# Riding feed-forward pieces moved one to two head slots later in an attention loop

## What was changed

Twelve of the feed-forward's pieces are given other slot numbers. Nothing is added or removed, and POOL's program is unchanged.

| piece | slot before | slot now |
|---|---|---|
| x_CEN of the input, DVE | 1 | 2 |
| x_SQ of it, ACT | 2 | 3 |
| x_SS of it, DVE | 4 | 4 |
| x_XN, DVE | 6 | 7 |
| turn of x_XN on PE, x_XT on ACT | 7 | 8 |
| D1Z and gelu, PE and ACT | 8 to 11 | 9 to 12 |
| D2, PE | 13 | 14 |
| x_R, DVE | 14 | 15 |
| turn of x_R, PE | 15 | 16 (next group's 0) |
| x_CEN of the output, DVE | 16 | 17 (1) |
| x_SQ of it, ACT | 17 | 18 (2) |
| x_SS of it, DVE | 18 | 20 (4) |
| x_HB, DVE | 21 | 22 (6) |

```diff
@@ DVE
-                    if k in (1, 16):
-                        i = k // 16
+                    if k in (2, 17):
+                        i = k // 17
...
-                    if k in (4, 18):
-                        i = k // 18
+                    if k in (4, 20):
+                        i = k // 20
...
-                    if k in (6, 21):
-                        i = k // 21
+                    if k in (7, 22):
+                        i = k // 22
...
-                    if k == 14:
+                    if k == 15:
@@ PE
-                    if k == 15:
+                    if k == 16:
                         pe.wait_ge(sem("x_r"), g + 1)
```

More of the change, by code:

```diff
@@ L1041, in feed_forward @@
                 def feed_forward(g, k):
-                    if k in (2, 17):
-                        i = k // 17
+                    if k in (3, 18):
+                        i = k // 18
                         act.wait_ge(sem(f"x_cen{i}"), g + 1)
                         nc.scalar.activation(fSQ[:, i], fCEN[:, i], ACT.Square, scale=HID ** -0.5).then_inc(sem(f"x_sq{i}"), 1)
-                    if k == 7:
+                    if k == 8:
                         act.wait_ge(sem("x_xt"), g + 1)
@@ L1049, in feed_forward @@
                                              scale=FW[:, L1:L1 + 1]).then_inc(sem("x_xt_sb"), 1)
-                    if 8 <= k <= 11:
-                        i = k - 8
+                    if 9 <= k <= 12:
+                        i = k - 9
                         act.wait_ge(sem("x_h"), 4 * g + i + 1)
@@ L1156, in feed_forward @@
                                start=True, stop=True).then_inc(sem("x_h"), 1)
-                    if k == 13:
+                    if k == 14:
                         pe.wait_ge(sem("x_g"), 4 * g + 4)
```

## What the kernel has to compute

```python
for l in range(L):
    f = jnp.fft.rfft(x, axis=1, norm='ortho')
    ...
    x = _ln(y + x, fln_w[l], fln_b[l])
    h = jax.nn.gelu(jnp.einsum('bsh,hf->bsf', x, d1_w[l]) + d1_b[l], approximate=False)
    h = jnp.einsum('bsf,fh->bsh', h, d2_w[l]) + d2_b[l]
    x = _ln(h + x, iln_w[l], iln_b[l])
...
qkt = jnp.einsum('bifh,bjfh->bijh', q, k)
attn = jax.nn.sigmoid(qkt * SCALE)
wv = jnp.einsum('bijh,bjfh->bifh', attn, v)
```

## Where the time went without the edit

| what | value |
|---|---|
| median of 3 runs | 1449.9 us (1448.33 to 1452.75) |
| profiled execution | 1449.41 us |
| its span | 1447.6 us |
| PE busy | 1216.8 us, 84% of the span |
| DVE busy | 970.2 us, 67% |
| ACT busy | 895.4 us, 62% |
| POOL busy | 569.1 us, 39% |
| granted TensorE clock, mean | 0.976 |

### One profiled run, no edit

How to read it: one execution, slowest core, us unless ns; L and a number is a source line. 1 busy time by engine, 2 the same in 40 slices (tenths; PEclk the granted TensorE clock), 3 DMA queues, 4 the chain that set the end, 5 groups by cost and what they waited for, 6 DMA issues and landing times. The chain is left out here.

```text
span 1447.6 us, 34415 instructions
## 1 busy us (share of the span) xinstructions
PE 1216.8 (84%) x12899; PEld 812.6 (56%) x12899; DVE 970.2 (67%) x1822; ACT 895.4 (62%) x1534; POOL 569.1 (39%) x612
## 2 busy tenths in 40 slices
PE   0141479977499999999999999998999999999998
PEld 0141464455277777777777777785444444444443
DVE  0179658944566667676677666665777778778774
ACT  2010017722277777777777777775778777777775
POOL 5778017941112222222222221112655655654653
PEclk9999989988699999999999999998999999999999
DMA  4621130011000000000000000000000000000000
GB/s 53 126 63 20 35 112 1 0 55 53 1 2 2 2 0 0 0 0 0 0 0 0 0 0 0 1 2 1 7 7 7 12 6 6 11 6 6 11 6 12
DMA packets 52782, 22.59 MB, mean 16 GB/s; under 512 B 35060, under 2 KB 50842, under 8 KB 52698
## 3 DMA queue, kind: packets, MB, share of 16 engines
q1 hardware_dynamic: 49525, 18.53, 5.7%
q0 software_dynamic: 3200, 3.28, 1.3%
HBM read 18.37 MB, written 3.43 MB: 15 GB/s over the span
## 5 line engine op out<-in xcount | busy, mean ns | idle before, releaser
L1474 ACT ACTIVATE m_G<-m_PH,B1S,SC 128x400 f32<-128x400 f32 x512 | 309.7, 690 | 69.9 <-PE m_PH L1517 69.9
L1060 ACT ACTIVATE a_AT<-a_PS,SC 100x800 f32<-100x800 f32 x256 | 237.4, 928 | 27.7 <-PE a_PS L1107 23.7
L888 DVE TENSOR_TENSOR a_TS<-a_PTT,a_TS 64x400 f16<-64x400 f32 x256 | 146.4, 572 | 83.2 <-ACT a_TS L1039 78.4
L1107 PE MATMUL a_PS<-a_TS,a_H 128*64 128x200 f16 (+1 forms) x2048 | 199.1, 250 | 0.0
L1107 PE MATMUL a_PS<-a_TS,a_L 128*64 128x200 f16 (+1 forms) x2048 | 198.8, 249 | 0.0
L1195 PE MATMUL a_PO<-a_AT,a_U 100*64 100x200 f32 x2048 | 196.1, 332 | 0.0
L1532 PE MATMUL m_PY<-m_G,W2S 128*64 128x400 f32 x1024 | 194.6, 502 | 0.0
L1039 ACT CAST a_TS<-a_PTT 64x400 f16<-64x400 f32 x256 | 124.3, 485 | 83.3 <-PE a_PTT L1107 79.1
L1516 PE MATMUL m_PH<-m_H,W1S 128*128 128x400 f16 x512 | 172.5, 337 | 0.0
L1436 POOL TENSOR_TENSOR m_ACC<-m_ACC,m_YW 128x400 f32<-128x400 f32 x112 | 116.7, 1042 | 142.0 <-DVE m_YW L1375 142.0
L1517 PE MATMUL m_PH<-m_L,W1S 128*128 128x400 f16 x512 | 171.8, 336 | 0.0
(11 more groups left out here) (227 smaller groups left out, 2305.7 us busy)
## 6 DMA issues: line engine op xcount, KB each, us to landing
T<-kernels_dram SPq DMA_DIRECT2D x32, 312.5 KB
out_dram<-m_OUT SPq DMA_DIRECT2D x16, 200.0 KB
Z<-in_L_tok_item_emb_dram,IDX POOLq DMA_INDIRECT x100, 3.3
W1N<-in_L_ffn_W_dram SPq DMA_DIRECT2D x2, 512.0 KB
POS<-in_L_tok_pos_emb_dram SPq DMA_DIRECT2D x2, 350.0 KB
W1R<-in_L_ffn_W_dram SPq DMA_DIRECT2D x1, 512.0 KB
W2S<-in_L_ffn_W_dram SPq DMA_DIRECT2D x1, 512.0 KB
D1Z<-in_L_tok_d_w_dram SPq DMA_DIRECT2D x2, 128.0 KB
```

Source lines behind the costliest of these rows:

```text
L888: nc.vector.tensor_tensor(ts[other, h % 2, :], PTT[own, 0:NC], ts[own, h % 2, :], ALU.subtract).then_inc(sem("a_tlow"), 1)
L1060: nc.scalar.activation(AT[k][:], PS[k % 2][0:S, :, 0:NC], ACT.Tanh, scale=SC[0:S, 0:1]).then_inc(sem("a_tanh"), 1)
L1107: last = nc.tensor.matmul(out[lo:hi], w[:, lo:hi], x, **flags)
L1474: nc.scalar.activation(G[e % 2][:, k, c, :], PH[i][:, 0:NC], ACT.Gelu, bias=B1S[:, e, c:c + 1], scale=SC[:, 2:3]).then_inc(sem("m_gelu"), 1)
```

## A guess before measuring

PE's stream and its waits for DVE's `query_low` were taken as the bound. Stretches of 8.77, 7.89, 6.46 and 15.38 gave 38.50 against 38.69 us, 2.5 over 13 groups, ends cancelling: 1449.9 to 1447.4, range 1438 to 1453.

## Timing with the edit

New time over old: 0.9961, so close to no change.

The changed kernel takes 1443.57 us (median of 9 runs, 1442.58 to 1445.95), the kernel before 1448.82 us (9 runs beside them). The ratio is 0.9961, with a 95% interval from 0.9951 to 0.9972: 5.3 us or 0.39% faster. I had forecast 1447.4 us from a kernel before at 1449.9, a gain of 2.5 us and too small to be told from none. I had put the most weight, 0.55, on a change under 0.3%; the measured one lies just beyond, on the faster side, which had 0.35, though its interval begins at 0.28%.

What follows compares the result with a forecast made beforehand.

Steps and rivals of the forecast that it cites:

- Slots 0 to 3: Query step of slot 0 to that of slot 4: 8.77 us instead of 9.10, a gain of 0.33.
- The boundary's wait: PE's 1.45 us idle before slot 2's query step: to go, mostly turned into a wait at slot 4.
- the wait at slot 4: PE's idle before slot 4's query step: to grow from 0.18 us to 0.4 or more.
- Slots 4 to 7: Query step of slot 4 to slot 7's third block of values: turn of x_XN leaves, 7.89 us instead of 8.73.
- Slots 7 to 10: Third block of values to slot 10's query step: x_XN held by POOL's write of X, 6.46 us instead of 5.28.
- two gaps: DVE gaps behind a copy that waited, 0.60 or 0.72 us each; 0.72 assumed, with 0.60 the group gains 0.24 more.
- Slots 10 to 15: Slot 10's query step to the next group's: turn of x_R goes, a D1Z product comes, 15.38 us instead of 15.58.
- The ends: Up to slot 10 of group 0, 0.68 us gained; in group 14, 0.5 to 1 us lost; both taken to cancel.
- The sum: Loop group of 38.50 us against 38.69: 0.19 less, 13 times, 2.5 us in all.
- x_XN first: Rival in slots 7 to 10: x_XN starts before X, which is held instead; group 38.02 us, kernel 1441; chance 0.18.
- No hold: Rival in slots 7 to 10: x_XN and X do not delay each other; group 37.59 us, kernel 1435.5; chance 0.12.
- ACT late: Rival: ACT's cast late for slot 3's `query_low`, against a reckoned margin of 0.35 us; with late turns 1452 to 1456, chance 0.15.

Runs made afterwards that it cites:

- e9: Kernel before with the output's x_CEN in slot 1, its x_SQ in slot 2 and its x_SS in slot 3; 1437.95 us, ratio 0.9925.
- e7: Changed kernel with x_HB back in slot 5 and the output's x_SS one slot earlier, in slot 3; 1432.62 us, ratio 0.9884.
- e4: Kernel before with only the output's x_CEN moved from slot 0 to 1, x_SQ from 1 to 2, x_SS from 2 to 4; 1448.62 us, ratio 0.9995.
- e8: Kernel before with the input's half in the previous group's slots 10, 13, 14, x_XN in 4, output's x_CEN, x_SQ, x_SS, x_HB in 1, 2, 4, 5; 1428.56 us.
- e1: Changed kernel with x_HB back in slot 5, everything else as changed; 1435.38 us, ratio 0.9906.
- e5: Changed kernel with POOL's write of X covering only four of a group's eight tiles, so X is incomplete; 1436.4 us, ratio 0.9911.
- e6: Kernel before with the output's x_CEN, x_SQ, x_SS in slots 1, 2, 4 and the input's x_CEN, x_SQ in 2, 3; 1444.52 us, ratio 0.9965.
- e2: Changed kernel with x_HB one slot further still, behind x_XN in slot 7; 1483.34 us, ratio 1.0255.

## Review

### Why the prediction was right, and where it was not

**Slots 0 to 3.** The stretch took 8.64, predicted 8.77. The boundary's wait is gone and the one at slot 4 grew, as said. DVE's chain from its first copy to the query step it frees took 8.42 (503.85 to 512.27), not 8.54. The term off is that of x_R: I charged 0.65, and the next instruction starts 0.55 behind it, which is 0.10 of the 0.12. That the wait at slot 4 would be 0.4 or more was wrong: 0.29.

```profile
504.57 0.63 DVE L919 SCALAR_TENSOR_TENSOR x_R<-x_PF,D2B,x_XT 128x400 f32<-128x400 f32 x1
505.12 0.41 DVE L857 TENSOR_REDUCE a_SUM<-X 100x4 f32 x1
```

**Slots 4 to 7.** 7.90, predicted 7.89.

**Slots 7 to 10.** The mechanism held: X was issued first, x_XN was held until 0.13 before X's end and lasted 1.46, PE idled before its turn, and X went back to 1.27. The sizes were too large: 1.46 where I had put about 1.6, 0.82 of idle where I had put about 1.1, and the stretch by 0.13, 6.33 instead of 6.46. x_XN came at V+1.36, as reckoned; but x_HB followed its copy by 0.61 (518.33 to 518.94), not by the 0.72 I had taken, so the write of X stood at V+1.00 rather than V+1.13. I had named as open whether two gaps are 0.60 or 0.72, which is 0.24 together, and that is just what the group gained over the sum (38.50 less 38.26). One of the two gaps, though, was not at the place I meant: the copies of slot 0 and of V, which had waited, kept their 0.72 (503.85 to 504.57, 520.81 to 521.53), and the second 0.1 was behind x_R. That the sum of the misses is just the 0.24 is luck.

That x_XN and X delay each other, and in which order, agrees with the Trainium skill, page "SBUF — State Buffer", section "Who interferes with whom": a DVE instruction with two SBUF inputs and a GpSimd instruction that reads SBUF contend, and whichever is issued first goes. Held for the whole recorded instruction, x_XN would have ended 0.13 later than it did, and in e9 would have been held by 0.11, where its duration of 0.68 shows no hold. Here the measurement decides; whether POOL is still at work in the last 0.13 of its row, no run shows.

**Slots 10 to 15.** 15.38, as predicted.

**The ends.** The head gained 0.53, where I had 0.68 (first cast to the query step of slot 10 in group 0: 389.04 to 410.08 before, 391.02 to 411.53 after). The tail, from slot 10 of group 13 to the end of the stage, lost 0.6, where I had 0.5 to 1: in group 14 DVE's centring waits for X and PE idles 0.81 before slot 10's query step.

```profile
943.31 0.42 DVE L857 TENSOR_REDUCE a_SUM<-X 100x4 f32<-100x256 f32 x1 [0.86 <-POOL X L1003]
```

```profile
946.05 0.36 PE L1107 MATMUL a_PTT<-a_H,AS 128*64 128x400 f16 x2 [0.81 <-DVE a_TS L888]
```

**The sum.** From slot 10 of group 0 to that of group 13 it takes 503.13 us before (410.08 to 913.21) and 497.60 after (411.53 to 909.13): 5.53 less, against 5.45 in the whole stage and 5.3 between the medians. Head and tail did cancel, to 0.1. The sum of the prediction had 2.5 for these 13 groups, and the difference of 3.0 is the two mis-sized gaps, 13 times 0.24. So the gain came out at twice the forecast, by two gaps of DVE of a tenth of a microsecond each.

One reading of the prediction was not right: the 28 waits of the earlier trace rows are not two in each of 14 groups but 15 long ones and 13 short ones, as groups 1 and 14 have no short one. The groups of the loop, on which the sum rests, have both.

**The rivals.** x_XN first (1441): not so, X led by 0.36 in the group shown, and x_XN was the one held in every group in which they met. No hold (1435.5): not in this kernel; e7, which makes it so, reached 1432.62. ACT late: no, the cast for slot 3's `query_low` ended at 511.50 and DVE began that at 511.64, a margin of 0.14, though, and not the 0.35 that I had:

```profile
511.01 0.49 ACT L1039 CAST a_TS<-a_PTT 64x400 f16<-64x400 f32 x1
```

```profile
511.64 0.58 DVE L888 TENSOR_TENSOR a_TS<-a_PTT,a_TS 64x400 f16<-64x400 f32 x1
```

And what none of the rivals had: that POOL's powers had moved too, by x_SS. In the kernel after they end at 519.19, just before DVE's x_HB is done at 519.62, and so cost nothing; e4 shows the same move costing all of the gain. That the prediction could leave POOL's powers out and be right was luck, by a margin of 0.43:

```profile
517.55 1.64 POOL L995 TENSOR_TENSOR x_RS<-x_RS,NHALF 100x8 f32<-100x8 f32 x1
```

### What to carry to other kernels

When pieces move on a shared schedule, follow the slowest queue among the helpers as closely as the bound engine: one sum moved by one slot let two POOL powers of 1.64 us end 1.3 us sooner, and with them the POOL instruction that had held x_XN was over when x_XN came, worth 10.7 us (e4 against e9). A wait that is taken away is a gain only if what it hid does not meet something else; look for pairs of DVE and POOL instructions that would run at the same time. Work that does not depend on the group before it, as the input's half here, can be done there, where DVE has room: e8, which does so and moves the output's pieces too, gained 20.7 us, and the best without it, e7, 16.7.

### What the runs showed of the hardware

**The hold has a fixed end.** In the meetings of DVE's scaling and POOL's affine instructions the held one did its full own time from 0.13 before the recorded end of the other: for e4, 519.06 less 0.13 plus 0.68 is 519.61, and x_XN ends at 518.17 plus 1.44, which is 519.61; X, held in turn, ends at 520.74, and 519.61 less 0.13 plus 1.27 is 520.75. The kernel before, e1, e5, e6, e9 and the kernel after agree within 0.01. The x_XN of e9 that was not held fits as well: 0.13 before the end of POOL's instruction (516.59) is 516.46, and it was issued at 516.48.

**Not every POOL instruction holds.** In the kernel before, a DVE scaling with two SBUF inputs was issued 1.01 us into a power of 1.64 us on 100 x 8 numbers, and kept its usual 0.69. Nor does the start of a power hold for long: in e4 DVE's x_HB was issued at 516.23, 0.05 into the power of 516.18, and took 0.70. The rows of the kernel before:

```profile
511.76 1.64 POOL L995 TENSOR_TENSOR x_RS<-x_RS,NHALF 100x8 f32<-100x8 f32 x1
```

```profile
512.77 0.69 DVE L870 TENSOR_TENSOR a_XN<-a_CEN,a_RS 100x512 f32<-100x512 f32 x1
```

**The clock can fall after a short wait.** In e2 a wait of 2.4 to 2.65 us of PE, in an otherwise full stream, was followed by a granted clock of 0.50 in 8 of 13 cases (in the one shown until 3.4 us after the query step), and by the full clock in the other 5. In the loops of all other kernels, with waits of up to 1.46 us, it stayed at 1.00. What separates the 8 from the 5 stays open.

**A low clock that cost nothing.** In e1's profiled execution the clock read 0.5 in three slices of the early stage, where PE is busy for 4, 1 and 4 tenths, and its time of 1434.91 us is no longer than the 1434.89 to 1436.94 of its other executions, of which none had so low a mean clock (PE clock by slices, of e1):

```profile
PEclk9955589988699999999999999998999999999999
```
